# Attention B of a hybrid layer: who makes the signs, and in what order TensorE takes half-angle parts, products and cosines

### What does this kernel compute?

```python
q = _l2norm(to_heads(q)); k = _l2norm(to_heads(k)); v = to_heads(v)
cos = jnp.einsum('bhsd,bhtd->bhst', q, k)
g_dist = jnp.arccos(jnp.clip(cos, -1.0 + EPS, 1.0 - EPS))
attn_score = (1.0 + g_dist) ** (-3.2)
n_r = jnp.sum(attn_score, axis=-1)
n_c = jnp.sum(attn_score, axis=-2)
k_tilde = (n_r ** (-A))[..., :, None] * attn_score * (n_c ** (-A))[..., None, :]
probs = k_tilde / jnp.maximum(jnp.sum(k_tilde, axis=-1, keepdims=True), 1e-12)
out = jnp.einsum('bhst,bhtd->bhsd', probs, v)
```

### Which lines change?

Of each pair of the heads after the first, GpSimd (instead of VectorE) writes the sign mask for pairs 2 to 6, ahead of its square of the same pair; VectorE keeps pairs 0 and 1, right after their clips, and pair 7, after the head's sums. TensorE's order in the second half of a head changes: one or two half-angle parts stand ahead of each pair's products, and the next head's cosines come in smaller groups behind them. `ncol` moves from PSUM to SBUF, and the reciprocal is taken twice from it where it was copied before.

```diff
--- before.py
+++ after.py
@@ -46,6 +46,7 @@
 PAIRS = NT // 2
 BY_PE = (5, 7, 9, 11, 13, 15)
 PSC = 3
+POOL_SIGNS = (2, 3, 4, 5, 6)
 ONE8, TWO8 = 0x38, 0x40
 
 
@@ -1163,17 +1164,18 @@
                 u = sb("ab_u", [P, P], ctx=ctx)
                 least = sb("ab_least", [P, OWN_TILES], ctx=ctx)
                 rsum = sb("ab_rsum", [P, OWN_TILES], ctx=ctx)
+                ncol = sb("ab_ncol", [P, NT], ctx=ctx)
                 psC = [ps(f"ab_psC{i}", [P, UNIT], ctx=ctx) for i in range(PSC)]
                 psX = ps("ab_psX", [P, BANK], ctx=ctx)
                 sums = ps("ab_sums", [P, 4, P], ctx=ctx)
                 acc, psT = sums[:, 0, :], sums[:, 1, :]
-                ncol, rcol = sums[:, 2, 0:NT], sums[:, 3, 0:NT]
+                rcol = sums[:, 2, 0:NT]
                 u_view = psT.rearrange("p (j e) -> p j e", j=OWN_TILES)
                 two8 = two[:].bitcast(mybir.dt.float8e4)
                 neg8 = neg[:].bitcast(mybir.dt.float8e4)
                 cleared, stacks_in = sem("cleared"), [sem("stacks_in0"), sem("stacks_in1")]
                 c_ready, c_taken = sem("c_ready"), sem("c_taken")
-                neg_ready = sem("neg_ready")
+                dve_neg_ready, pool_neg_ready = sem("dve_neg_ready"), sem("pool_neg_ready")
                 squared, first_squared = sem("squared"), sem("first_squared")
                 rooted, arctaned = sem("rooted"), sem("arctaned")
                 halved, part_ready = sem("halved"), sem("part_ready")
@@ -1181,11 +1183,21 @@
                 f_ready = sem("f_ready")
                 scale_steps, scaled, pv_done = sem("scale_steps"), sem("scaled"), sem("pv_done")
                 acc_copied, u_turned, out_steps = sem("acc_copied"), sem("u_turned"), sem("out_steps")
-                n_loads, out_links, scale_links = 16 * (len(q_runs) + len(k_runs)), 4, 2
+                n_loads, out_links, scale_links = 16 * (len(q_runs) + len(k_runs)), 4, 1
 
                 def number(head, kind, n):
 
                     return (2 * head + (kind == "numerators")) * n_units + n
+
+                def pool_signed(head, p):
+
+                    return 2 * ((head - 1) * len(POOL_SIGNS) + sum(o <= p for o in POOL_SIGNS))
+
+                def dve_signed(head, p):
+
+                    if head == 0:
+                        return 2 * (p + 1)
+                    return 2 * (PAIRS + (head - 1) * (PAIRS - len(POOL_SIGNS)) + sum(o not in POOL_SIGNS for o in range(p + 1)))
 
                 def place_of(n):
                     return f[:, n // per_tile, n % per_tile * UNIT:(n % per_tile + 1) * UNIT]
@@ -1245,7 +1257,10 @@
 
                         def numerators(head, p):
 
-                            pe.wait_ge(neg_ready, head * NT + 2 * p + 2)
+                            if head > 0 and p in POOL_SIGNS:
+                                pe.wait_ge(pool_neg_ready, pool_signed(head, p))
+                            else:
+                                pe.wait_ge(dve_neg_ready, dve_signed(head, p))
                             for m in range(per_pair):
                                 unit(head, "numerators", p * per_pair + m)
 
@@ -1277,18 +1292,26 @@
                             cosines(0, p)
                         for h in range(H):
                             more = h + 1 < H
+
+                            def next_cosines(p, some):
+                                if more and p < PAIRS:
+                                    cosines(h + 1, p, some)
+
                             for p in range(PAIRS):
                                 numerators(h, p)
                             minus_half_angle(h, 0)
+                            minus_half_angle(h, 1)
+                            next_cosines(0, [0])
+                            minus_half_angle(h, 2)
+                            next_cosines(0, [1, 2])
                             for p in range(PAIRS):
-                                minus_half_angle(h, 3 * p + 1)
-                                if more:
-                                    cosines(h + 1, p, range(PSC))
-                                minus_half_angle(h, 3 * p + 2)
+                                minus_half_angle(h, 3 * p + 3)
                                 products(h, p)
-                                minus_half_angle(h, 3 * p + 3)
-                                if more:
-                                    cosines(h + 1, p, range(PSC, per_pair))
+                                minus_half_angle(h, 3 * p + 4)
+                                next_cosines(p, [3])
+                                next_cosines(p + 1, [0])
+                                minus_half_angle(h, 3 * p + 5)
+                                next_cosines(p + 1, [1, 2])
 
                             pe.wait_ge(acc_copied, h + 1)
                             pe.wait_ge(out_steps, h * out_links)
@@ -1321,7 +1344,7 @@
 
                             dve.wait_ge(c_taken, number(head, "cosines", (p + 1) * per_pair))
                             nc.vector.tensor_scalar(neg[:, 2 * p:2 * p + 2, :], f[:, 2 * p:2 * p + 2, :], 0.0, ONE8,
-                                                    ALU.is_lt, ALU.mult).then_inc(neg_ready, 2)
+                                                    ALU.is_lt, ALU.mult).then_inc(dve_neg_ready, 2)
 
                         def tangents(head, p):
 
@@ -1344,8 +1367,8 @@
                             link = Linked(dve, scale_steps, (head * PAIRS + p) * scale_links)
 
                             dve.wait_ge(f_ready, head * NT + 2 * p + 2)
+                            nc.vector.reciprocal(vst[:, tiles, HD], ncol[:, tiles])
                             link(nc.vector.reciprocal(rcol[:, tiles], ncol[:, tiles]))
-                            link(nc.vector.tensor_copy(vst[:, tiles, HD], rcol[:, tiles]))
                             nc.vector.tensor_tensor(vst[:, tiles, 0:HD], VO[:, head, tiles, :],
                                                     rcol[:, tiles].unsqueeze(2).broadcast_to([P, 2, HD]), ALU.mult).then_inc(scaled, 1)
 
@@ -1379,9 +1402,9 @@
                             for p in range(PAIRS):
                                 scale_values(h, p)
                                 if more:
-                                    if p > 0:
-                                        pair_signs(h + 1, p - 1)
                                     clip_cosines(h + 1, p)
+                                    if p not in POOL_SIGNS and p < PAIRS - 1:
+                                        pair_signs(h + 1, p)
                             copy_sums(h)
                             if more:
                                 pair_signs(h + 1, PAIRS - 1)
@@ -1392,7 +1415,14 @@
                         for h in range(1, H):
                             for p in range(PAIRS):
 
-                                pool.wait_ge(neg_ready, h * NT + 2 * p + 2)
+                                if p in POOL_SIGNS:
+
+                                    pool.wait_ge(c_taken, number(h, "cosines", (p + 1) * per_pair))
+                                    nc.gpsimd.tensor_scalar(neg[:, 2 * p:2 * p + 2, :], f[:, 2 * p:2 * p + 2, :], 0.0, ONE8,
+                                                            ALU.is_lt, ALU.mult).then_inc(pool_neg_ready, 2)
+                                else:
+
+                                    pool.wait_ge(dve_neg_ready, dve_signed(h, p))
                                 nc.gpsimd.tensor_tensor(flat(2 * p, 2 * p + 1), flat(2 * p, 2 * p + 1), flat(2 * p, 2 * p + 1),
                                                         ALU.mult).then_inc(squared, 2)
 
@@ -1405,7 +1435,7 @@
                                 act.wait_ge(squared, (head - 1) * NT + 2 * p + 2)
                             else:
 
-                                act.wait_ge(neg_ready, 2 * p + 2)
+                                act.wait_ge(dve_neg_ready, dve_signed(0, p))
                                 nc.scalar.activation(pair, pair, ACT.Square).then_inc(first_squared, 1)
 
                                 act.wait_ge(first_squared, p + 1)
```

### Where does the old version spend its time?

One profiled execution on the slowest core, in us unless ns is written; L12 is line 12 of the kernel. 1 busy time (PEld: TensorE's weight loads), 2 busy tenths in 40 slices (PEclk: granted clock), 3 DMA queues, 4 the chain that ended last, 5 costly groups with the idle time before them and its releaser, 6 DMA issues. The chain is left out here.

```text
span 3264.8 us, 29767 instructions; the slowest of 8 cores (3257.4 to 3264.8 us)
## 1 busy us (share of the span) xinstructions
PE 2296.8 (70%) x10916; PEld 872.6 (27%) x10980; DVE 2591.2 (79%) x3044; ACT 2353.2 (72%) x2086; POOL 891.1 (27%) x244
## 2 busy tenths in 40 slices
PE   4699999896636667666676666766666676666756
PEld 3233333443402222222222122222222222122213
DVE  3887787265769898898988989899898998989833
ACT  1166666400248898898988979889798988989881
POOL 0100000000100615426153352623516244261500
PEclk8799999898857888888888888888888888888877
DMA  2000000100110000000000000000000000000001
GB/s 65 22 16 16 11 16 11 30 1 15 55 42 10 1 10 1 10 10 0 10 1 10 10 0 10 1 10 10 1 10 1 10 4 7 10 1 0 1 0 38
DMA packets 28240, 39.76 MB, mean 12 GB/s; under 512 B 5824, under 2 KB 23104, under 8 KB 28096
## 3 DMA queue, kind: packets, MB, share of 16 engines
q1 hardware_dynamic: 28096, 37.86, 4.2%
HBM read 27.68 MB, written 9.96 MB: 12 GB/s over the span
## 5 line engine op out<-in xcount | busy, mean ns | idle before, releaser
L1396 POOL TENSOR_TENSOR ab_f<-ab_f 128x4096 f32<-128x4096 f32 x120 | 841.5, 7013 | 1323.1 <-DVE ab_neg L1323 1323.1
L1260 PE MATMUL ab_psX<-ab_f,ab_per_right 128*128 128x512 f32 x768 | 459.6, 683 | 295.9 <-ACT ab_f L1426 295.9
L1318 DVE TENSOR_SCALAR ab_f<-ab_psC 128x1024 f32<-128x1024 f32 x512 | 589.9, 1213 | 26.1 <-PE ab_sums L1272 13.2
L1332 DVE TENSOR_TENSOR ab_f<-ab_psC,ab_f 128x1024 f32<-128x1024 f32 x512 | 581.9, 1214 | 0.5
L1435 ACT ACTIVATE ab_f<-ab_f 128x2048 f32<-128x2048 f32 x256 | 487.9, 1906 | 1.0
L1230 PE MATMUL ab_psC<-ab_qs,ab_ks 97*128 97x512 bf16 (+1 forms) x1024 | 345.3, 435 | 201.1 <-DVE ab_f L1318 126.0
L1412 ACT ACTIVATE ab_f<-ab_f 128x4096 f32<-128x4096 f32 x128 | 451.4, 3604 | 0.4
L1444 ACT ACTIVATE ab_f<-ab_f 128x4096 f32<-128x4096 f32 x128 | 450.7, 3603 | 0.3
L1230 PE MATMUL ab_psC<-X 97*128 97x512 bf16 (+1 forms) x1024 | 336.7, 426 | 155.3 <-DVE ab_f L1318 122.0
L430 DVE TENSOR_REDUCE aa_pmax<-aa_ps 128x1 f32<-128x512 f32 (+3 forms) x640 | 357.1, 606 | 92.0 <-PE aa_ps L550 56.5
L1426 ACT ACTIVATE ab_f<-ab_psX 128x512 f32<-128x512 f32 x384 | 229.6, 598 | 267.1 <-PE ab_psX L1261 265.6
(11 more groups left out here) (187 smaller groups left out, 2251.0 us busy)
## 6 DMA issues: line engine op xcount, KB each, us to landing
f_ew<-in_expert_w SPq DMA_DIRECT2D x4, 1024.0 KB
aa_q<-parts_a_q SPq DMA_DIRECT2D x32, 96.0 KB
aa_k<-parts_a_k SPq DMA_DIRECT2D x32, 96.0 KB
parts_b_q<-pb_part SPq DMA_DIRECT2D x24, 128.0 KB
parts_b_k<-pb_part SPq DMA_DIRECT2D x24, 128.0 KB
X<-in_x SPq DMA_DIRECT2D x4, 512.0 KB, 7.9
parts_a_q<-pa_part SPq DMA_DIRECT2D x24, 64.0 KB, 2.0
parts_a_k<-pa_part SPq DMA_DIRECT2D x24, 64.0 KB, 2.0
```

The lines of the kernel that those rows point to most:

```text
L1260: nc.tensor.matmul(psX[:], per_right[:], f[:, i, c:c + BANK], start=True, stop=False)
L1318: nc.vector.tensor_scalar(place_of(n), psC[n % PSC][:], CLIP, -CLIP, ALU.min, ALU.max).then_inc(c_taken, 1)
L1332: nc.vector.tensor_tensor(place_of(n), psC[n % PSC][:], place_of(n), ALU.mult).then_inc(c_taken, 1)
L1396: nc.gpsimd.tensor_tensor(flat(2 * p, 2 * p + 1), flat(2 * p, 2 * p + 1), flat(2 * p, 2 * p + 1), ALU.mult).then_inc(squared, 2)
```

### How long did it take before?

| | us |
|---|---|
| time, median of 3 | 3291.8 (3289.87 to 3297.98) |
| profiled execution, its own time | 3266.89 |
| span of its slowest core | 3264.8 |
| VectorE busy in the span | 2591.2 |
| ScalarE busy | 2353.2 |
| TensorE busy with matmuls | 2296.8 |
| GpSimd busy | 891.1 |

### What was expected?

GpSimd's chain, 21 + 8 x 7.0 + 5 x 3.8 + 2 = 98 us, then ScalarE's root (3.6) and arctangents (30.1), bounds a head at 131.7 us. Saving 6.4 x 15 = 96 us, and some 20 more, gives 3185 us, range 3090 to 3300.

### Did it help?

The kernel now needs 20.9% more time.

The changed kernel takes 3985.9 us (median of 4, 3974.1 to 4041.8) against 3294.9 us before on the same chips: ratio 1.209, 95% interval 1.203 to 1.214. It is slower by 691 us; the forecast was 3185 us, between 3090 and 3300. The profiled execution spans 3972.3 us on its slowest core (3264.8 before); its two dies agree, so the loss is the kernel's own, and the ratio leaves out the longest of the four runs, in which one die was slower.

A forecast was written before the change was run, and what follows sets the result against it.

The forecast's parts named there:

- who paces: Attention B, one head: ScalarE has work in nearly all of 138.1 us, its only large idle time waiting for TensorE's half-angle parts.
- the 16.4 us a head: ScalarE's wait for TensorE's half-angle parts in attention B; removing it alone would give 121.7 us a head, about 3046 us.
- the chain that would replace it: GpSimd's squares and signs in attention B end at 98 us; one root and arctangents follow, 131.7 us a head.
- the sign's length: One sign on GpSimd, 4096 elements: estimated 3.8 us from a 256-element copy of 0.40 us, five signs a head.
- The rival: GpSimd's sign costs as much as a square, 7.0 us: chain sets 147.7 us a head, about 3435 us; slower 0.17.
- the 6.4 us: Upper bound for a GpSimd copy of 4096 elements, scaled from 0.40 us for 256, fixed cost included.

### Why was the prediction wrong?

**The main cause.** Five of eight signs of a head now run on GpSimd, where a comparison with 0 times 56 takes 13.98 us on 128x4096 f32, against 2.29 us for the same instruction undisturbed on VectorE:

```profile
2090.38 2.29 DVE L1323 TENSOR_SCALAR ab_neg<-ab_f 128x4096 uint8<-128x4096 f32 x1
```

GpSimd makes sign and square of a pair one behind the other, 20.9 us a pair, and ScalarE's roots wait for the squares: 861.6 us in all, a wait that was not there before. With the five signs replaced by an instruction of 3.60 us, and all else as changed but the size of the unit vectors, the program took 3208 us (0.971 of the time before) in place of 3986; that run leaves these signs out and shows only the time. With the signs alone moved and the rest undone it took 4021 us. With the rest alone and no sign moved it took 3225 us (0.982). With two signs moved in place of five it took 3471 us (1.049).

**Right: who paces.** The prediction said that ScalarE paces a head of 138.1 us, and that its wait for TensorE's half-angle parts was the time to be had. After the change that wait fell from 265.6 to 94.6 us in the program, and the stretch of logarithms from 79.1 to 67.5 us a head. That is 11.4 of the 16.4 us a head which the prediction counted on. The new wait is larger: less the old one's shrinking it is 861.6 - 171.0 = 690.6 us, of the 707.5 by which the profiled execution became longer (691 between the medians).

**Right: the chain that would replace it.** The prediction reckoned that squares and signs on GpSimd become a chain, begun 21 us after the table load and followed by one root and the arctangents, 33.7 us. The trace after has the first square at 21.3 us and 33.1 us from the last square to the next table load. With five signs of 13.98 us put in, 21 + 8 x 7.0 + 5 x 13.98 + 2 gives 149 us; the trace has 151. With the form of 3.60 us in the sign's place, close to the 3.8 assumed, a head took 133.4 us where the prediction had 131.7, and the time of 3208 us lies inside its range: the rest of the sum holds.

**Wrong: one term, the sign's length.** The prediction estimated 3.8 us, from a copy of 256 elements on GpSimd (0.40 us). The copy was estimated well: on 4096 elements it takes 3.60 us. The step that failed was to let a copy stand for a comparison with a product. No row of the trace before had such an instruction on GpSimd. Five signs at 10.2 us more than assumed are 51 us a head, 764 us in 15 heads; 3185 + 764 = 3949, near the 3986 measured.

**The rival had the right term and half its size.** It let a sign on GpSimd cost as much as a square, 7.0 us, and gave about 3435 us. The sign was the one term without a row of its own, and a head turns from gain to loss at about (138.1 - 131.7) / 5 + 3.8 = 5.1 us a sign, less than the 6.4 us that the prediction gave as the most a copy could take. So the range should have reached far above 3300 us, and slower deserved more than 0.17.

The Trainium skill, "GPSIMD Engine Reference", section "Engine selection", says that GpSimd is about half as fast as VectorE on two inputs and roughly at line rate on one. By that a sign, which reads one tensor, would cost about as much as a copy. The trace does not agree: a copy takes 3.60 us, but a product with one constant 10.54 and the sign 13.98, and the measurement decides; the square of two reads, 7.01 us, was not run on VectorE.

**Not the cause.** TensorE's granted clock fell from 0.86 to 0.77 over the span. By stretch it was 0.88 in the logarithms and 0.86 in the roots and arctangents before; after the change it is 0.90 in the logarithms and 0.65 in the roots (start and end us, length, then busy us of PE, PEld, DVE, ACT, POOL, then the clock):

```profile
1992.95:2060.40 67.45, 51.27 (x243) 18.47 (x243) 42.87 (x52) 61.78 (x65) 43.90 (x5) 0.90 0.00 1
2060.40:2147.86 87.46, 44.70 (x143) 14.59 (x143) 46.19 (x41) 30.00 (x10) 83.79 (x9) 0.65 0.00 0
```

In the second stretch GpSimd is busy 83.8 of 87.5 us and all others about half of it or less. The mean of 0.65 lies between the two levels, 1.2 GHz (0.50) and 2.4 GHz: it is 1.00 from 2085 to 2095 us and 0.50 from 2116 to 2137, where TensorE has 7.2 us of work. With TensorE's new order and no sign moved the clock stood at 0.86, and with the instruction of 3.60 us in the sign's place at 0.84 to 0.85. So the lower clock comes with the wait for GpSimd and does not cause it. What the sums in SBUF are worth by themselves was not tried.

### What carries over to other kernels?

An instruction that moves to another engine is costed by a row of that engine with that operation; where the trace has none, the estimate spans from a copy to the dearest thing known, and the break-even length says how much rides on it. Even that span can fall short: the dearest row here was a square of 7.0 us, and the sign took twice that, as one instruction timed alone would have shown. An idle engine (GpSimd was busy 27% of the span before the change) can still set the pace when its work lies between two stages of the pacing engine: what counts is when its last piece ends, here 151 us after the start of a head that had taken 138. Look also at the parts of a change one by one: with all signs left to VectorE the rest of the change was worth 1.8%, and the signs on GpSimd hid it.

### What did the runs show of the hardware that was not expected?

GpSimd's time for 128x4096 f32 hangs on the operation (each form timed once, the sign and the square also in the kernel): 3.60 us for a copy, into f32 or bytes, and for a minimum with a maximum; 7.01 us for a product of two tensors; 10.5 us for a product or a comparison with one constant; 13.98 us for a comparison with a product, into bytes, f32 or bf16 alike. So a square from two reads of a tensor is cheaper there than a product with a constant. Why is not shown by these runs.

VectorE's sign and GpSimd's instructions hold each other up. In the changed kernel's timeline (start us, duration us):

```profile
2065.38 7.01 POOL L1426 TENSOR_TENSOR ab_f<-ab_f 128x4096 f32<-128x4096 f32 x1
...
2066.38 8.17 DVE L1346 TENSOR_SCALAR ab_neg<-ab_f 128x4096 uint8<-128x4096 f32 x1
...
2072.36 16.02 POOL L1421 TENSOR_SCALAR ab_neg<-ab_f 128x4096 uint8<-128x4096 f32 x1
```

VectorE's sign, 2.29 us alone, starts one microsecond into a square and ends at 2074.55, 2.2 us after the square has ended at 2072.39; GpSimd's next sign takes 2.04 us longer than its 13.98. With all signs on VectorE, a sign that starts 1.3 us before the end of a square (2043.60, against 2044.90) also ends 2.2 us after it. With two signs on GpSimd, a sign of VectorE that starts 0.1 us after one of GpSimd's takes 16.03 us, 2.1 more than GpSimd's 13.97. So in these rows the one waits for the other's whole instruction, however long that is; a long instruction on GpSimd is paid on VectorE too. The Trainium skill, "Advanced Engine Details and Errata", section "VectorE Performance Modes", says that GpSimd's instructions and VectorE's two-port modes block each other. The trace agrees on the blocking; no row names the mode in which VectorE's sign runs.
